# Who makes the first bf16 part of k, and in which order VectorE masks k and places q, in the attention of the second layer

## The chip, the cores and the metric

The kernel runs on the 8 cores of one Trainium2 chip. Each core computes one sequence of the batch (512 tokens of 128 features) on its own; the cores share nothing but the memory that the weights are read from. The time is that of the slowest core in microseconds (us) on the device. Five engines work side by side in a core: PE (TensorE, matrix products), DVE (VectorE), ACT (ScalarE), POOL (GpSimd) and SP, whose queue issues the transfers. An engine starts its instructions in order and they wait for each other through semaphores.

## What is computed

Four stages, each of them normed on its way in and added, normed, to the running x:

```
x = x + ln(L0_attn(ln(x)))     # attention in the frequency domain
x = x + ln(L0_ffn(ln(x)))      # 8 experts, 2 for each token, and a shared one
x = x + ln(L1_attn(ln(x)))     # causal softmax attention, 16 heads of 8 features
x = x + ln(L1_ffn(ln(x)))      # weights mixed from 8 sets, gelu
```

The change lies in the third stage, of which the reference computes

```
q = x @ Wq + bq;  k = x @ Wk + bk;  v = x @ Wv + bv
scores = (q . k + causal mask) / sqrt(8)
out = softmax(scores) @ v
```

## The kernel before

**Three bf16 parts.** q and k are wanted almost as precise as in f32, and products are taken in bf16. So each is cut into three bf16 parts: part 0 is the value with its bias, rounded to bf16; part 1 is what is left over, rounded; part 2 what is left then. All three stand in the tile `qkp` (part, q or k, token). q lies in PSUM bank 0 and k in bank 1, as 128 features by 512 tokens in f32, where PE put them with two products each (`project`, L661), one for each half of the tokens. The product of the second half counts `a_rest[q]` or `a_rest[k]` up. ACT (L444 to L448) then makes part 0 of q, part 0 of k, part 1 of q, part 1 of k, part 2 of q, part 2 of k, each with one ACTIVATE that reads the whole bank, adds the bias and writes bf16, and counts `a_part` up. Between them PE takes a part off what stands in the bank (`subtract`, L678: minus identity times the part), which lets ACT go on to the next part.

**Two uses of the parts.** The first use is a rough score, from part 0 of q and k alone, of which only the largest of each row is wanted, as the shift of the softmax. For it DVE masks q four times (`q_in_place`, one for each head of a group, L1073), and k once for each of four groups of heads: `k_in_group` 0 by DVE (L1081), 1 to 3 by ACT (L453). PE then writes banks of rough scores (`max_scores`, L684; 11 banks for each group g), and DVE takes each bank's maxima (L1110, later L1106), one bank behind the other. The first bank, (0,0), waits for `k_in_group` 0 and two masked q (`a_qm` 2), the second, (0,1), for all four (`a_qm` 4). The second use is the exact score: all parts go out to DRAM, six stores by SP (L260, in the order in which ACT makes them), and come back as tiles `Q` and `K`, with the parts side by side on 72 partitions (L267, L277), and a row with the shift (L293, after the maxima of the group). PE multiplies them (`exp_scores`, L720), ACT takes the exponentials, PE weighs `V` with them.

**The order around the change.** It is written out by hand. After the projections and the four products for `V` (L672), PE's list goes: take part 0 of q off, take part 0 of k off, rough banks (0,0) and (0,1), take part 1 of q off, take part 1 of k off, then 17 more rough banks (L788 to L793), four products on a tile of zeros, and the exact scores of group 0, which wait for their loads. So the taking off of part 1 is queued behind both first banks. DVE's list has the two first masked q, then `k_in_group` 0, then the two other masked q, then all maxima. SP's list has the six stores, the loads of group 0, the shift row of group 0.

Of the kernel before, what the change touches and what calls it, by code (L numbers as in the profile page):

```python
# [15 lines left out]
ALU = mybir.AluOpType  # L16
# [101 lines left out]
def build(nc, a, out):  # L118

    with ExitStack() as ctx:  # L120
        def sb(name, shape, dt=F32):
            return ctx.enter_context(nc.sbuf_tensor(name, shape, dt))

        def sem(name):
            return ctx.enter_context(nc.semaphore(name))

        def sems(names):
            return [sem(n) for n in names.split()]

        ps = ctx.enter_context(nc.psum_tensor("banks", [P, 8, 512], F32))  # L130


        packs, w = {}, {}
# [49 lines left out]
        qkp = sb("qkp", [P, PARTS, 2, S], BF16)  # L183
        q_in_place, k_in_group = sb("q_in_place", [P, HG, S], BF16), sb("k_in_group", [P, G, S], BF16)
# [34 lines left out]
        a_xn, a_tr, a_xT, a_v, a_qm, a_km, a_vb, a_ones = sems("a_xn a_tr a_xT a_v a_qm a_km a_vb a_ones")  # L219
        a_rest, a_part = ([sem(f"{n}_{which}") for which in "qk"] for n in ("a_rest", "a_part"))  # L220
# [180 lines left out]
        def _(act):  # L401
# [40 lines left out]
                nc.scalar.activation(xT[:, tokens], ps[:, 6 + half, tokens], ACT.Copy).then_inc(a_xT, 1)  # L442
            act.wait_ge(loaded["p6"], 16)
            for i in range(PARTS):  # L444
                for which in range(2):
                    act.wait_ge(a_rest[which], i + 1)
                    nc.scalar.activation(qkp[:, i, which, :], ps[:, which, :], ACT.Identity, bias=w["b" + "qk"[which]])\
                        .then_inc(a_part[which], 1)  # L448
# [62 lines left out]
        def _(pe):  # L511
# [270 lines left out]
            def next_maxima(n):  # L782
                for g, k in [b for _, b in zip(range(n), banks)]:
                    if g and k == SHIFT_TURN:
                        shift_turn(g - 1)
                    max_scores(g, k)
# [7 lines left out]
            for n in range(G * NEXP + 10):  # L794
                if n < G * NEXP:
                    exp_scores(*divmod(n, NEXP))
                    next_maxima(1)
                if n == NMAX * (G - 1) - LEAD + 1:
                    shift_turn(G - 1)
                for lag, key_tile in WEIGH_AFTER:  # L800
                    if n - lag == NEXP * (G - 1):
                        weigh(G - 1, key_tile)
                for g, lag in enumerate(WEIGH_TOGETHER):
                    if n - lag == NEXP * g:
                        for _, key_tile in WEIGH_AFTER:
                            weigh(g, key_tile)
                g, j = divmod(n - OUTPUTS_AFTER, NEXP)
                if j == 0 and g >= 0:
                    turn_outputs(g)
# [51 lines left out]
        def _(dve):  # L861
# [210 lines left out]
            def place_queries(v):  # L1072
                nc.vector.tensor_scalar(q_in_place[:, v, :], qkp[:, 0, 0, :], w["in_place"][:, v:v + 1], None, ALU.mult)\  # L1073
                    .then_inc(a_qm, 1)

            dve.wait_ge(a_part[0], 1)
            for v in range(HG // 2):
                place_queries(v)
            dve.wait_ge(a_part[1], 1)

            nc.vector.tensor_scalar(k_in_group[:, 0, :], qkp[:, 0, 1, :], w["in_group"][:, 0:1], None, ALU.mult)\  # L1081
                .then_inc(a_km, 1)
            for v in range(HG // 2, HG):
                place_queries(v)

# [170 lines left out]
```

## Time and profile before

| | |
|---|---|
| times of three runs | 115.7, 116.33, 118.1 us; median 116.33 us |
| the profiled execution | 116.39 us, of which 114.3 us lie between the first and the last instruction of its slowest core (core 0); 2.1 us lie around it |
| spans of the eight cores | 111.4 us (core 4) to 114.3 us (core 0); core 1 112.6 us |
| granted clock of TensorE | 0.985 to 1.000 of full speed, a mean for each core |
| busy on core 0 | PE 98.1 us (86%), DVE 72.9 us, ACT 48.7 us, POOL 39.6 us |

All times below are counted from the first instruction of the core in question. The third stage runs from about 40 us to 89 us. A row of the timeline gives start, length, engine, line, operation, what it writes and reads, the shape, how many instructions were merged into the row, and in square brackets how long the engine had been idle and who ended that. A length goes to the end of the last write, so two rows of one engine may overlap by their tails. "xT,p" are the projections of q and k (each as two rows, for f32 takes two passes), "p,xT" those of v, "qkp,minus" the taking off, "k_in_group,q_in_place" and "causal,ident" the rough banks, "Q,K" the exact scores.

### The profile page before, as it was taken

Reading aid. Unit: us, or ns where it says so; the run is one execution under the profiler, and the core shown is the slowest. Engines: PE = TensorE matmul, PEld = TensorE weight load, DVE = VectorE, ACT = ScalarE, POOL = GpSimd, SP = SyncE. Lnnn points to the kernel's source line nnn. Section 1 sums busy time; section 2 is a strip of 40 time slices with the busy share of each in tenths; the row PEclk is TensorE's granted clock in tenths of the full one; section 3 lists DMA queues with packets and bytes.
Section 4 is the critical chain, followed back from the end, with each engine's and each line's share of the span. In section 5 each row is a group of like instructions: output and inputs, shape, how many; then the busy total and the mean of one; then the engine's idle time right before and its main releaser. Section 6 shows DMA issues by size and latency. Waiting matters only on the chain.

```text
span 114.3 us, 1964 instructions; the slowest of 8 cores (111.4 to 114.3 us)
## 1 busy us (share of the span) xinstructions
PE 98.1 (86%) x672; PEld 53.4 (47%) x672; DVE 72.9 (64%) x260; ACT 48.7 (43%) x72; POOL 39.6 (35%) x95
## 2 busy tenths in 40 slices
PE   5999989899998799788598999888988987899920
PEld 2457553447884375242263265344434333553920
DVE  0442459479897819999399748914122892499281
ACT  4000550256781157910197648746795004127200
POOL 2099418640005603500026305422452477100080
PEclk9999999999999999999999999999999999999996
DMA  2999999998100005536611601500000000000003
GB/s 50 171 294 334 285 354 351 344 318 302 42 0 6 0 3 137 139 89 140 159 32 52 159 0 34 176 1 6 0 0 0 6 0 0 0 0 0 0 0 92
DMA packets 4448, 11.65 MB, mean 102 GB/s; under 512 B 677, under 2 KB 2710, under 8 KB 4183
## 3 DMA queue, kind: packets, MB, share of 16 engines
q1 hardware_dynamic: 4437, 11.53, 34.2%
q8 instruction: 5, 0.08, 0.3%
q14 instruction: 4, 0.03, 0.1%
q10 hardware_dynamic: 2, 0.00, 0.0%
HBM read 10.45 MB, written 1.05 MB: 101 GB/s over the span
## 4 chain that ended last, share of the span: by engine, by line
PE 55%; DVE 19%; DMA 7%; issue 6%; ACT 4%; POOL 4%; SPq 2%; DVEq 0%; ACTq 0%
PE banks L513 51%; DMA K<-k_parts 5%; POOL rstd L312 3%; DVE st L866 2%; DMA q_parts<-qkp 2%; DVE u L1106 2%; ACT probs L474 2%; PE banks L776 2%; PE banks L616 2%; DVE u L1039 1%; PE banks L535 1%; DVE xn L881 1%; DVE prod L918 1%; DVE mv L872 1%; DVE x L909 1%
## 5 line engine op out<-in xcount | busy, mean ns | idle before, releaser
L474 ACT ACTIVATE probs<-banks 128x1024 f32<-128x1024 f32 x20 | 19.9, 1024 | 13.7 <-PE banks L513 13.7
L513 PE MATMUL banks<-idle 128*128 128x512 bf16 x76 | 22.3, 423 | 1.8 <-DVE idle L986 1.2
L385 POOL TENSOR_SCALAR_AFFINE_SELECT probs<-probs 128x256 f32<-128x256 f32 (+1 forms) x28 | 11.8, 442 | 27.6 <-ACT probs L474 27.3
L1110 DVE TENSOR_REDUCE mx<-banks 128x2 f32<-128x512 f32 (+3 forms) x28 | 16.3, 645 | 4.6 <-PE banks L513 4.4
L513 PE MATMUL banks<-k_in_group,q_in_place 128*128 128x256 bf16 (+3 forms) x64 | 16.2, 301 | 2.6 <-DVE mx L1110 1.3
L513 PE MATMUL banks<-Q,K 73*128 73x384 bf16 (+2 forms) x64 | 13.7, 300 | 1.5 <-DMA K<-k_parts 1.3
L513 PEld LDWEIGHTS banks<-idle 128*128 128x128 bf16 x76 | 7.2, 106 | 12.2 <-issue 3.4
L319 POOL TENSOR_TENSOR ve<-mv,eps 128x2 f32<-128x2 f32 (+1 forms) x9 | 1.8, 195 | 29.1 <-DVE mv L872 29.1
L513 PEld LDWEIGHTS banks<-k_in_group,q_in_place 128*128 128x128 bf16 x64 | 5.6, 96 | 11.0 <-DVE mx L1106 3.6
L513 PE MATMUL banks<-xT,p 128*128 128x256 f32 (+2 forms) x24 | 9.5, 512 | 1.2 <-ACT xT L494 0.8
L513 PE MATMUL banks<-probs,V 128*32 128x512 f32 (+3 forms) x128 | 9.8, 437 | 0.6 <-POOL probs L385 0.6
L339 POOL TENSOR_SCALAR x<-x,shift_of 128x128 f32<-128x128 f32 x12 | 7.3, 628 | 7.1 <-DVE mx L1110 5.1
L1106 DVE CUSTOM_DVE_ANT_0 u<-banks,later 128x384 bf16<-128x384 f32 (+1 forms) x16 | 9.2, 620 | 0.5 <-PE banks L513 0.5
L513 PEld LDWEIGHTS banks<-Q,K 73*128 73x128 bf16 x64 | 5.6, 98 | 5.9 <-DMA K<-k_parts 1.8
L513 PE MATMUL banks<-causal,ident 128*128 128x128 bf16 (+1 forms) x36 | 8.1, 236 | 0.0
L1120 DVE COPY p<-banks 128x512 f32<-128x512 f32 (+1 forms) x4 | 2.1, 555 | 8.3 <-PE banks L513 8.3
L1039 DVE SCALAR_TENSOR_TENSOR u<-banks,gate 128x704 bf16<-128x704 f32 x8 | 6.8, 886 | 0.5 <-PE banks L513 0.3
L434 ACT ACTIVATE hid<-banks 128x640 bf16<-128x640 bf16 (+1 forms) x8 | 5.8, 757 | 2.2 <-PE banks L616 2.1
L312 POOL TENSOR_TENSOR rstd<-vx,minus_half 128x2 f32<-128x2 f32 x8 | 5.7, 715 | 2.2 <-DVE vx L937 2.1
L312 POOL TENSOR_TENSOR rstd<-ve,minus_half 128x2 f32<-128x2 f32 (+1 forms) x9 | 6.2, 691 | 0.7
L1149 DVE SCALAR_TENSOR_TENSOR p<-TW2T,gates,p 128x256 f32<-128x256 f32 x16 | 6.4, 476 | 0.0
L513 PEld LDWEIGHTS banks<-probs,V 128*32 128x32 f32 x128 | 3.8, 109 | 5.5 <-issue 3.0
(139 smaller groups left out, 147.0 us busy)
## 6 DMA issues: line engine op xcount, KB each, us to landing
TW1T<-in_TW1T SPq DMA_DIRECT2D x1, 2048.0 KB, 17.9
TW2T<-in_TW2T SPq DMA_DIRECT2D x1, 2048.0 KB, 23.3
p<-in_p SPq DMA_DIRECT2D x2, 704.0 KB, 9.9
Q<-q_parts SPq DMA_DIRECT2D x4, 288.0 KB
K<-k_parts SPq DMA_DIRECT2D x12, 96.0 KB
p<-in_p SPq DMA_DIRECT2D x1, 731.5 KB, 12.9
p<-in_p SPq DMA_DIRECT2D x2, 256.0 KB, 6.0
p<-in_p SPq DMA_DIRECT2D x1, 416.0 KB, 7.0
```

Source lines behind the costliest of these rows:

```text
L312: nc.gpsimd.tensor_tensor(o[:, tiles], source[:, tiles], minus_half[:, tiles], ALU.pow).then_inc(n_rstd, 1)
L339: last = nc.gpsimd.tensor_scalar(x[:, t, :], x[:, t, :], shift_of[:, t:t + 1], None, ALU.subtract)
L385: last = nc.gpsimd.affine_select(out=diagonals, in_=diagonals, pattern=[[0, diagonals.shape[1]], [1, P]], base=0, channel_multiplier=-1, c ...
L434: nc.scalar.activation(hid[:, t % 2, first:end, :], ps[:, 4 + half, :].bitcast(BF16)[:, 0:(end - first) * P].rearrange("p (c s) -> p c s", ...
L474: nc.scalar.activation(probs[:, g % 2, 2 * j:2 * j + 2, :], ps[:, bank:bank + 2, :], ACT.Exp, scale=SCALE)\
L513: return nc.tensor.matmul(o, lhsT, rhs, start=start, stop=stop, **kw)
L616: last = nc.tensor.transpose(ps[:, 4 + half, :].bitcast(BF16)[:, (c - first) * P:(c - first + 1) * P], u[:, t % 2, c * P:(c + 1) * P], ide ...
L776: last = nc.tensor.transpose(ps[:, 7, t * P:(t + 1) * P], oT[:, g % 2, t * P:(t + 1) * P], ident[:])
L1039: nc.vector.scalar_tensor_tensor(out=o, in0=ps[:, 2 * half:2 * half + 2, 0:PAIR].rearrange("p k (e n) -> p k e n", e=2), scalar=0.0, in1=g ...
L1106: nc.vector.tensor_tensor_reduce(out=u[:, n % 2, 0:width], in0=ps[:, maxima_in(n), 0:width], in1=later[:, S - width:S], scale=1.0, scalar= ...
L1110: nc.vector.tensor_reduce(out=mx[:, first:first + heads, t], in_=scores, op=ALU.max, axis=AX_X)\
L1149: added = nc.vector.scalar_tensor_tensor(out=mW2[:, cols], in0=TW2T[:, expert, cols], scalar=gates[:, expert:expert + 1], in1=before[:, cols],
```

## The change

DVE makes part 0 of k from PSUM as its first act in the third stage, with an addition of the bias, masks it at once for group 0, and only then places q, four times in a row. ACT's list loses its second cast; the other five stay in their order. PE, POOL and SP have the same instructions in the same order.

```diff
             for i in range(PARTS):
-                for which in range(2):
+                for which in range(2 if i else 1):
                     act.wait_ge(a_rest[which], i + 1)
                     nc.scalar.activation(qkp[:, i, which, :], ps[:, which, :], ACT.Identity, bias=w["b" + "qk"[which]])\
                         .then_inc(a_part[which], 1)
...
+            dve.wait_ge(a_rest[1], 1)
+            nc.vector.tensor_scalar(qkp[:, 0, 1, :], ps[:, 1, :], w["bk"], None, ALU.add).then_inc(a_part[1], 1)
+            dve.wait_ge(a_part[1], 1)
+            nc.vector.tensor_scalar(k_in_group[:, 0, :], qkp[:, 0, 1, :], w["in_group"][:, 0:1], None, ALU.mult)\
+                .then_inc(a_km, 1)
             dve.wait_ge(a_part[0], 1)
             for v in range(HG // 2):
                 place_queries(v)
-            dve.wait_ge(a_part[1], 1)
-
-            nc.vector.tensor_scalar(k_in_group[:, 0, :], qkp[:, 0, 1, :], w["in_group"][:, 0:1], None, ALU.mult)\
-                .then_inc(a_km, 1)
             for v in range(HG // 2, HG):
                 place_queries(v)
```

DVE's list where the third stage begins, behind the last instruction of the norm (L955), in the kernel before; the line is followed by operation, what it writes and reads, the columns, and the semaphores it waits for:

```order
L955 TENSOR_SCALAR xn<-x,mean_sum,rstd 128x128
L1073 TENSOR_SCALAR q_in_place<-qkp,p 128x512 [waits a_part_q,p6_loaded]
L1073 TENSOR_SCALAR q_in_place<-qkp,p 128x512
L1081 TENSOR_SCALAR k_in_group<-qkp,p 128x512 [waits a_part_k]
L1073 TENSOR_SCALAR q_in_place<-qkp,p 128x512 x2
L1110 TENSOR_REDUCE mx<-banks 128x2 [waits a_mx]
```

And in the changed one:

```order
L955 TENSOR_SCALAR xn<-x,mean_sum,rstd 128x128
L1077 TENSOR_SCALAR qkp<-banks,p 128x512 [waits a_rest_k,p6_loaded]
L1079 TENSOR_SCALAR k_in_group<-qkp,p 128x512 [waits a_part_k]
L1073 TENSOR_SCALAR q_in_place<-qkp,p 128x512 [waits a_part_q]
L1073 TENSOR_SCALAR q_in_place<-qkp,p 128x512 x3
L1111 TENSOR_REDUCE mx<-banks 128x2 [waits a_mx]
```

There are six instructions now ahead of the first maxima where there were five, the first of them reads PSUM, the second waits for the first, and all four placings of q stand behind both.

PE's list behind the projections, the same in both kernels (here from the kernel before), from the taking off of part 0 to that of part 1:

```order
L513 MATMUL banks<-qkp,minus 128x512 [waits a_part_q,minus_made]
L513 MATMUL banks<-qkp,minus 128x512 [waits a_part_k]
L513 MATMUL banks<-k_in_group,q_in_place 128x256 [waits a_qm,n_sum,a_km,causal_made]
L513 MATMUL banks<-causal,ident 128x128
L513 MATMUL banks<-k_in_group,q_in_place 128x256
L513 MATMUL banks<-causal,ident 128x128
L513 MATMUL banks<-k_in_group,q_in_place 128x128 [waits a_qm]
L513 MATMUL banks<-k_in_group,q_in_place 128x128 x3
L513 MATMUL banks<-causal,ident 128x512
L513 MATMUL banks<-qkp,minus 128x512 [waits a_part_q]
L513 MATMUL banks<-qkp,minus 128x512 [waits a_part_k]
```

Nothing moved here; the row with the second "waits a_qm" is the first product of bank (0,1), which waits for all four masked q, and the two takings off of part 1 follow it.

## Rows read from the trace of the kernel before

**Rows 1.** Chain of waits, core 0, 38 to 75 us: start, length, what.

```profile
43.50 1.32 PE banks L513 x10
44.84 0.70 ACT qkp L447
45.56 2.26 DMA q_parts<-qkp
...
47.91 0.87 SPq L267
...
49.80 5.59 DMA K<-k_parts
```

**Rows 2.** Timeline of PE, core 0, narrow windows from 40.9 to 58.5 us.

```profile
40.93 0.70 PE L513 MATMUL banks<-xT,p 128*128 128x256 f32 x2
...
41.68 0.38 PE L513 MATMUL banks<-xT,p 128*128 128x256 f32 x1
...
42.78 0.38 PE L513 MATMUL banks<-qkp,minus 128*128 128x512 bf16 x1
...
43.98 0.40 PE L513 MATMUL banks<-k_in_group,q_in_place 128*128 128x128 bf16 x4
...
44.43 0.38 PE L513 MATMUL banks<-qkp,minus 128*128 128x512 bf16 x1
...
55.76 0.38 PE L513 MATMUL banks<-Q,K 73*128 73x512 bf16 x1 [1.34 <-DMA K<-k_parts]
```

**Rows 3.** Timeline of DVE, core 0, narrow windows from 42.4 to 44.4 us.

```profile
42.52 0.35 DVE L1073 TENSOR_SCALAR q_in_place<-qkp,p 128x512 bf16<-128x512 bf16 x1 [2.56 <-ACT qkp L447]
42.78 0.35 DVE L1073 TENSOR_SCALAR q_in_place<-qkp,p 128x512 bf16<-128x512 bf16 x1
43.05 0.35 DVE L1081 TENSOR_SCALAR k_in_group<-qkp,p 128x512 bf16<-128x512 bf16 x1
...
43.57 0.35 DVE L1073 TENSOR_SCALAR q_in_place<-qkp,p 128x512 bf16<-128x512 bf16 x1
```

**Rows 4.** Timeline of ACT, core 0, narrow windows from 41 to 44 us.

```profile
41.72 0.69 ACT L447 ACTIVATE qkp<-banks,p 128x512 bf16<-128x512 f32 x1 [0.85 <-PE banks L513]
42.31 0.68 ACT L447 ACTIVATE qkp<-banks,p 128x512 bf16<-128x512 f32 x1
43.20 0.69 ACT L447 ACTIVATE qkp<-banks,p 128x512 bf16<-128x512 f32 x1 [0.21 <-PE banks L513]
```

**Rows 5.** Timeline of SP's queue, core 0, 39 to 50 us.

```profile
43.05 0.59 SPq L260 DMA_DIRECT2D k_parts<-qkp  x1
```

**Rows 6.** Chain of waits, core 1, 43 to 60 us.

```profile
45.17 7.67 DVE mx L1110 x14
...
52.89 4.99 PE banks L513 x35
```

**Rows 7.** Lines by form, DVE, core 0: busy us, mean ns, idle before.

```profile
L1039 DVE SCALAR_TENSOR_TENSOR u<-banks,gate 128x704 bf16<-128x704 f32 x8 | 6.8, 886 | 0.5 <-PE banks L513 0.3
...
L881 DVE TENSOR_SCALAR xn<-banks,mv,rstd 128x128 f32<-128x128 f32 x4 | 1.4, 398 | 0.0
L1120 DVE COPY p<-banks 128x512 f32<-128x512 f32 x2 | 1.4, 692 | 5.5 <-PE banks L513 5.5
...
L1010 DVE COPY pb<-banks 128x128 f32<-128x128 f32 x1 | 0.3, 291 | 0.6 <-PE banks L513 0.6
```

**Rows 8.** Chain of waits, core 0, whole span: two chained instructions of DVE.

```profile
24.28 0.20 DVE biased L1022
24.50 0.44 DVE ahead L1026
```

**Rows 9.** Windows, core 0: length, busy times with counts, granted clock, DMA share, GB/s.

```profile
40.00:44.00 4.00, 3.88 (x23) 2.51 (x24) 1.41 (x5) 2.45 (x5) 0.00 (x0) 1.00 0.07 17
44.00:48.00 4.00, 3.42 (x23) 1.55 (x23) 3.91 (x8) 3.56 (x7) 2.36 (x4) 1.00 0.65 180
52.00:56.00 4.00, 2.34 (x12) 0.85 (x13) 2.58 (x6) 0.00 (x0) 0.00 (x0) 1.00 0.66 144
56.00:60.00 4.00, 4.00 (x34) 2.42 (x33) 3.47 (x6) 3.15 (x4) 0.69 (x2) 1.00 0.26 75
```

**Rows 10.** Timeline of PE, core 1: products on zeros, first exact score.

```profile
53.17 1.03 PE L513 MATMUL banks<-idle 128*128 128x512 bf16 x4
54.03 0.38 PE L513 MATMUL banks<-Q,K 73*128 73x512 bf16 x1
```

## The prediction

> **What bounds the kernel now.** I began with the chain of waits of core 0, the slowest core, around the changed lines [rows 1]. It goes through ten pieces of PE from 43.50 us on, the cast of part 2 of q by ACT at 44.84, the store of that part (2.26 us to landing), the load of Q, the loads of K (5.59 us), and then the exact scores, before which PE stood still for 1.34 us [rows 2]. So the stage hangs on how early the last part of q leaves. I then asked what sets that. Part 2 cannot be cast before PE has taken part 1 off, which PE does at 44.43, straight behind the rough bank (0,1) at 43.98 [rows 2]. That bank waits for all four masked q. DVE starts the first of them at 42.52 and the last at 43.57, which ends at 43.57 + 0.35 = 43.92 [rows 3], and PE begins 0.06 us later. What ends the wait is thus DVE's row of five masks, not the cast of k on ACT. The masks follow each other every 0.26 us (42.52, 42.78, 43.05) [rows 3], so k's mask in their midst was held up by nothing either: part 0 of k was there at 42.31 + 0.68 = 42.99 [rows 4], and DVE was free at 43.05.
>
> On core 1 the chain is another one: from bank (0,2) on, 14 maxima of DVE one behind the other, 7.67 us from 45.17 to 52.84, then PE [rows 6]; its exact scores follow the products on zeros with no gap [rows 10], so the loads had landed. But this chain also begins with PE's work behind bank (0,1). Both chains therefore pass through the moment at which the fourth masked q is ready. That moment is what the change must be judged by.
>
> **The change part by part.**
>
> ACT loses one cast of 0.68 us (42.31 to 42.99) [rows 4]. Its next one, part 1 of q, starts at 43.20, when PE's taking off of part 0 (42.78 + 0.38 = 43.16) is done [rows 2, 4]. PE starts that at 42.78 because the products for V lie ahead of it, though part 0 of q was ready at 42.41. None of this moves, so the slot that comes free on ACT stays empty: gain 0. Nor is part 1 of k earlier: ACT makes it behind part 1 of q.
>
> SP's queue: the store of part 0 of k is issued at 43.05, behind that of q [rows 5]. With k ready before that it is issued at the same time: 0. The two loads behind wait for the last stores, not for this one.
>
> PE: taking part 0 of k off could start some 0.05 us earlier, right behind that of q. PE waits for masks afterwards, so 0.
>
> DVE: here is the term that counts. The five masks began at 42.52. Now a cast stands ahead of them, and k's mask waits for its end.
> - Start of the cast. k's last product ends at 41.68 + 0.38 = 42.06 [rows 2]. The hand-off from one engine to another took 0.04 us for a single wait (43.16 to 43.20). For the two instructions that also wait for the pack p6, as the new cast does, it took 41.72 - 41.63 = 0.09 on ACT and 42.52 - 42.41 = 0.11 on DVE [rows 2 to 4]. I take 0.10: start at 42.16.
> - Length of the cast. The trace has no addition of this shape out of PSUM. The plain copy of 512 columns of f32 out of PSUM took 692 ns, and at 128 columns a copy took 291 and a TENSOR_SCALAR with two scalars out of a tile 398, so 107 ns for two scalars [rows 7]. With one scalar: 692 + 54 = 0.75 us. From below it is bounded by the 0.35 us of a masked q, same columns, bf16 out of SBUF [rows 3]; from above by the 886 ns of 704 columns out of PSUM [rows 7]. The copy is the nearest row by far. End of the cast: 42.91.
> - Hand-off of DVE to itself: 24.28 + 0.20 = 24.48, next at 24.50 [rows 8]: 0.02. The masks begin at 42.93.
> - Five masks take what they took: k's first, then q's. They begin 42.93 - 42.52 = 0.41 us later, and the fourth q is ready at 43.92 + 0.41 = 44.33.
>
> The order of the masks also matters for bank (0,0), which wants k and two q. It could start at 43.05 + 0.35 = 43.40 before; now the second q ends about 42.93 + 2 x 0.265 + 0.35 = 43.81. That bank takes PE less than the 0.5 us until the fourth q is ready, so it adds nothing to the 0.41.
>
> In the Trainium skill (VectorE: DVE Perf Modes, the section on the TRN2 errata) a PSUM-source operation is priced at 120 cycles plus one for each column at 0.96 GHz. That would be an estimate of 658 ns here, and a sum of 0.32 instead of 0.41; the copy's 692 ns lies 34 ns above it, and I keep to the row.
>
> Bounds of the term: with the cast at 0.35 and a hand-off of 0.04 the masks begin at 42.47, which is 0.05 earlier than now; with 0.89 and 0.11 they begin at 43.08, 0.56 later. So -0.05 to +0.56, and +0.41 taken.
>
> What lies behind shifts with it. Bank (0,1), the taking off of part 1, the cast and store of part 2, the loads, and on the other cores the chain of maxima are each started by what is ahead of them. No transfer or load with a fixed time of its own is waited for in this stretch, so I see no slack that would take the 0.41 us up. PE's wait of 1.34 us on core 0 is no slack: it ends with the loads, which come later by the same amount.
>
> Sum: 116.39 + 0.41 = 116.8 us for the profiled execution. That one lies 0.06 above the median of the runs (116.33), so against the median it is 116.7 us. This is 0.35% more than before, and about 2% is what a measurement of this kernel can tell from no change: the forecast is no change that can be told.
>
> **The rivals.**
>
> A: *the masks are not late.* If DVE adds out of PSUM at the speed of its bf16 masks (0.35 us), the masks start within 0.05 us of before, and the time is 116.3. The Trainium skill (ScalarE: Activation LUTs, Rules for kernel authors) sends additions and multiplications from ScalarE to VectorE, as up to about three times faster in bf16. What speaks against it in the rows: a copy of f32 out of PSUM took DVE 692 ns, and the cast that it takes over took ACT 684 [rows 4, 7]. The same time would come out if the 0.41 were lost in the scatter of the loads. Chance 0.15.
>
> B: *the loads of group 0 get worse.* They are issued 0.4 us later, and with them the shift row and group 1's loads behind them. Core 0 paid 1.34 us for loads that had landed in time on core 1 [rows 2, 10], so their length scatters by more than a microsecond. If the slowest core loses as much once more, the time is 116.7 + 1.3 = 118.0. Against it: nothing in the sizes, the number or the order of the transfers changes, and all issues move together. Chance 0.06.
>
> C: *the clock, on the side of slower.* PE idles ahead of the first two rough banks for about 0.4 us more. If the granted clock then fell from 2.4 to 1.2 GHz over one such stretch as 44 to 48 us, whose 3.42 us of PE would take twice as long [rows 9], the time would be 116.7 + 3.4 = 120.1. It decides from the first window with a clock under 1.00 behind the banks. Against it: the clock stayed at 1.00 through the stretch from 52 to 56 us, where PE was busy for only 2.34 of 4 us, and the one behind [rows 9]. The extra gap is a third of that one. Chance 0.02.
>
> D: *the earlier k pays,* through something that the rows don't show, by more than 2%. The whole of the five masks and the cast takes under 3 us, and the path through them can gain at most 0.05. Chance 0.02.
>
> **How the numbers follow.** The forecast has 0.75, A 0.15, B 0.06, C 0.02, D 0.02. The likeliest case gives 116.7. Slower by over 2% (118.7 and more) is C alone, 0.02; faster by over 2% (under 114.0) is D, 0.02; within 2% the rest, 0.96. For the range: A without the cast's cost is 116.3, and the lowest of the three runs lies 0.6 below the median, so 115.7 at the bottom; at the top the bound of +0.56 gives 116.9, and B reaches 118.0, of which I take in most, 117.8.
>
> **What would show it.** In the changed profile: the cast (L1077) starts 0.1 us behind the last product of k and lasts 0.70 to 0.80 us; k's mask starts within 0.03 us of its end. The fourth masked q ends about 2.3 us behind that product, against 43.92 - 42.06 = 1.86 before. PE's taking off of part 1 of q moves from 44.43 - 42.06 = 2.37 us behind that product to 2.78, and the store of part 2 with it, while part 1 of q is still cast 1.14 us behind the product. From there to the end of the core nothing but the scatter of the loads should differ. I am wrong if the cast is far shorter, if PE no longer waits for the fourth q, or if the delay is there at part 2 and gone at the first exact score.

## The result

| | before | changed |
|---|---|---|
| median of six runs | 116.01 us (115.46 to 118.10) | 117.42 us (116.88 to 118.14) |
| the profiled execution | 116.39 us | 118.14 us |
| its slowest core, first to last instruction | 114.3 us (core 0) | 116.1 us (core 5) |
| ratio, 95% interval | | 1.014, 1.0088 to 1.0193 |

The ratios in this document leave out runs more than 1.5% above the fastest of the same kernel, as disturbed, while medians are of all runs. The changed kernel is slower by 1.4%, which is inside the 2% that count as no change, but the interval does not reach down to the 0.35% of the forecast. The median, 117.42 us, lies 0.7 above the forecast 116.7 and inside its range of 115.7 to 117.8. So two questions are open: is the 0.41 us there, and where does the rest come from?

**The 0.41 us is there.** On the slowest core of the changed kernel the chain of waits now goes through VectorE. Columns: start, length, what.

```profile
42.30 0.76 DVE qkp L1077
43.09 0.35 DVE k_in_group L1079
43.44 0.80 DVE q_in_place L1073 x3
44.24 1.16 PE banks L513 x10
45.42 0.70 ACT qkp L447
46.13 2.24 DMA q_parts<-qkp
...
50.46 5.04 DMA K<-k_parts
```

Cast, mask of k and placed queries stand in it ahead of the pieces of [rows 1]. The timeline of the same core, first PE around them, then VectorE (start, length, engine, line, operation, shapes, idle time before and its releaser):

```profile
41.60 0.59 PE L513 MATMUL banks<-xT,p 128*128 128x256 f32 x2
...
44.22 0.27 PE L513 MATMUL banks<-k_in_group,q_in_place 128*128 128x256 bf16 x1 [0.71 <-DVE q_in_place L1073]
...
44.55 0.40 PE L513 MATMUL banks<-k_in_group,q_in_place 128*128 128x128 bf16 x4
...
45.00 0.38 PE L513 MATMUL banks<-qkp,minus 128*128 128x512 bf16 x1
```

```profile
42.30 0.75 DVE L1077 TENSOR_SCALAR qkp<-banks,p 128x512 bf16<-128x512 f32 x1 [2.21 <-PE banks L513]
43.09 0.35 DVE L1079 TENSOR_SCALAR k_in_group<-qkp,p 128x512 bf16<-128x512 bf16 x1
...
44.14 0.35 DVE L1073 TENSOR_SCALAR q_in_place<-qkp,p 128x512 bf16<-128x512 bf16 x1
```

k's last product ends at 41.60 + 0.59 = 42.19. Counted from there: the cast starts at 0.11 and lasts 0.75; the fourth query is ready at 2.30 (before 43.92 - 42.06 = 1.86); bank (0,1) starts at 2.36 (before 1.92); part 1 of q is taken off at 2.81 (before 2.37) [rows 2, 3]. Everything behind is 0.44 us later.

**A measure for each core.** For what follows I took, on each of the eight cores of a profile, the time from the last turn of normed tokens ahead of the projections ("ident,xn", just ahead of [rows 2]) to the first exact score, and the time from there to the core's end. Cores that do not wait for their loads give the first one sharply. On the changed kernel's core 0, with that turn at 38.06, PE goes from the products on zeros into the exact scores without a gap:

```profile
51.87 1.03 PE L513 MATMUL banks<-idle 128*128 128x512 bf16 x4
...
52.73 0.38 PE L513 MATMUL banks<-Q,K 73*128 73x512 bf16 x1
```

That is 52.73 - 38.06 = 14.67 us. Core 1 of the kernel before has its turn at 39.79 and its first exact score at 54.03 [rows 10], so 14.24. The difference is 0.43 us.

**The rest is not in that stretch.** From the first exact score to the end seven of the eight cores before took 58.5 to 58.6 us, and one (core 3) 60.2. Of the changed kernel five took 58.5 to 58.6, three (cores 2, 4 and 5) 60.2 to 60.3. The spans and mean granted clocks of the changed kernel's cores show which:

```profile
core 0: 111.3 us, clock 0.995
...
core 2: 113.3 us, clock 0.985
core 3: 114.1 us, clock 0.991
core 4: 113.0 us, clock 0.985
core 5: 116.1 us, clock 0.985
```

And these are windows of one microsecond on core 5, in the last stage (window, length, busy times with counts, then granted clock, DMA share and GB/s):

```profile
98.00:99.00 1.00, 0.91 (x12) 0.85 (x14) 0.39 (x3) 0.00 (x0) 0.00 (x0) 0.99 0.00 0
99.00:100.00 1.00, 1.00 (x8) 0.39 (x12) 0.93 (x5) 0.00 (x0) 0.00 (x0) 0.50 0.00 0
100.00:101.00 1.00, 1.00 (x11) 0.26 (x6) 1.00 (x3) 0.00 (x0) 0.00 (x0) 0.50 0.00 0
101.00:102.00 1.00, 1.00 (x8) 0.00 (x0) 1.00 (x4) 0.00 (x0) 0.00 (x0) 0.50 0.00 0
102.00:103.00 1.00, 1.00 (x8) 0.51 (x5) 1.00 (x3) 0.37 (x2) 0.00 (x0) 0.80 0.00 0
```

The clock is granted at 0.50, so 1.2 GHz, for a stretch of over 3 us while PE is busy throughout, and the core loses 60.2 - 58.55 = 1.65 us. The kernel before has the same on its core 3, which was not the slowest one:

```profile
96.00:97.00 1.00, 0.91 (x10) 0.66 (x13) 0.66 (x4) 0.00 (x0) 0.00 (x0) 0.91 0.00 0
97.00:98.00 1.00, 1.00 (x8) 0.27 (x4) 0.96 (x5) 0.00 (x0) 0.00 (x0) 0.50 0.00 0
```

The slowest cores of the two profiled executions thus differ by 1.8 us (116.1 to 114.3) mostly because one had the half-clock stretch and the other had not (60.24 and 58.58 us behind the first exact score). The turn came 0.13 us later (40.15 and 40.02), and between turn and first exact score they are nearly equal (15.68 and 15.74): the 0.43 us of the change are there, but this core waited 0.5 us less for its loads (0.84 and 1.34). The open question is whether the change brings the stretch about.

### The profile page after: what moved, and what is told of

Its sections match the earlier page's. It is cut to its first block, busy times and chain, and to the rows that moved or that the text cites. A ratio compares the mean times of both kernels' runs of the same rounds, so it can differ in the third digit from the quotient of the medians.

```text
span 116.1 us, 1964 instructions; the slowest of 8 cores (111.3 to 116.1 us)
## 1 busy us (share of the span) xinstructions
PE 99.8 (86%) x672; PEld 53.7 (46%) x672; DVE 73.8 (64%) x261; ACT 48.0 (41%) x71; POOL 39.4 (34%) x95
## 4 chain that ended last, share of the span: by engine, by line
PE 55%; DVE 21%; issue 6%; DMA 6%; ACT 4%; POOL 4%; SPq 2%; DVEq 0%; ACTq 0%
PE banks L513 50%; DMA K<-k_parts 4%; POOL rstd L312 3%; DVE st L866 2%; DMA q_parts<-qkp 2%; DVE u L1107 2%; ACT probs L474 2%; PE banks L776 2%; PE banks L616 2%; DVE u L1039 1%; PE banks L535 1%; DVE xn L881 1%; DVE prod L918 1%; DVE mv L872 1%; DVE x L909 1%
```

## The experiments

"Unhindered" is the time from the turn to the first exact score on cores that did not wait for their loads. Where runs are compared, all kernels of a group ran on the same chip: the first three sections on one, the later ones on another.

### The changed kernel again

No edit.

> The changed kernel once more. The profiles show it 0.43 us behind the kernel before from the first transposes of the third stage to the first exact score (14.67 us against 14.24 on cores that did not wait for their loads), and three of its eight cores (against one) with a stretch of some 3.3 us at 1.2 GHz in the last stage, on which the time from the first exact score to the end was 60.2 instead of 58.55 us. Theory P (placing): only the 0.43 us belong to the change, and the share of cores with the slow stretch is the same in both kernels; then the ratio here is 1.004 and the cores with a mean clock of 0.985 are as many in the runs before as in these. Theory C (clock): the change brings the slow stretch to more cores; then the ratio stays near 1.014 and the changed kernel has more than twice as many cores at 0.985. Theory L (loads): the later loads land later by more than the 0.43 us; then PE's wait at the first exact score is over 1.3 us in the median of the cores, against 0.5 before.

Six more runs: median 117.90 us (117.03 to 118.03), ratio 1.0115 (1.0046 to 1.0185) to 29 runs of the kernel before. Unhindered 14.68. Theories P and C part on the share of cores with the stretch. A mean clock of 0.985 or less marks it well: in the ten profiles of this document all ten cores so marked have it, each beginning 43.1 to 43.6 us behind the first exact score, and no other core has. (Means of 0.987 to 0.999 come from a clock of 0.50 at the very end, behind PE's last work.) With this group and the later ones there are 52 runs of the kernel before, with 95 of 416 cores so marked (0.23), and 12 of the changed one, with 23 of 96 (0.24). Theory C, which wanted more than twice the share, falls; 12 runs don't exclude a smaller shift. So does L fall: beyond the unhindered time the cores waited for their loads 0.35 us in the median here and 0.76 in the first profile of the changed kernel, 0.60 before; over 1.3 was asked for. But the ratio that P expected (1.004) was not met: it lies just outside the interval.

Part of that lies in which runs are compared: the ratio counts 18 of the 29 runs of before and all of the changed kernel's, whose fastest run is itself later. With all runs kept, the medians are 116.82 (52 runs) and 117.69 us (12 runs), 0.87 apart. The mean over single cores, which no longest-of-eight stretches, is 112.77 us on the 272 cores of the runs of before that the ratios count and 113.22 on the changed kernel's 96, 0.45 apart, where 0.43 was expected from the profile. But that choice drops the longest runs of one kernel only. Over all 416 cores of before the mean is 113.05, 0.17 apart, and without two runs of over 123 us it is 112.96, 0.26 apart. Whole runs thus put the change's cost at 0.2 to 0.9 us and no closer; it is the stretch from turn to first exact score that gives 0.43.

### Products on zeros in the last stage, before and changed

```diff
-WARM_TURN = ((1, 2), (1, 2), (1, 0))
+WARM_TURN = ((1, 2), (1, 2), (1, 2))
-WARM_GATES = (2, 0)
+WARM_GATES = (3, 1)
```

PE had these gaps there (core 0 before, timeline of PE):

```profile
95.01 0.70 PE L513 MATMUL banks<-xT,p 128*128 128x256 f32 x2 [0.32 <-ACT xT L494]
...
96.40 0.70 PE L513 MATMUL banks<-xT,p 128*128 128x256 f32 x2 [0.47 <-ACT xT L494]
...
97.75 0.61 PE L513 MATMUL banks<-hsum,p 128*128 128x1 f32 x4 [0.22 <-ACT p L498]
```

> The kernel before with four more products on zeros in the last stage: two behind the second turn of the normed tokens, one behind the gate's first product, one behind the gates, where PE stood still for 0.47, 0.22 and 0.3 us. If idle time of PE there is what the slow stretch follows, no core shows a clock of 0.985, and the slowest core is some 1.0 us faster than before in the median (ratio 0.990). If the slow stretch has another cause, the share of cores at 0.985 stays, and the ratio is 1.000 to 1.003.

> The changed kernel with the same four products. Theories P and C both: without the slow stretch it is 0.43 us behind e2 (ratio to e2 1.004), so about 0.994 of the kernel before. Theory L: it stays over 1 us behind e2. If the products do not take the slow stretch away, the ratio to the kernel before is that of e1.

On all 16 cores of the two profiles the time from the first exact score to the end is 58.6 to 58.7 us; no 60.2 is left. In 24 runs 3 of 192 cores have a mean clock of 0.985 or less, against 0.23 of the cores without the edit. Core 4 of the first of them (window, length, busy, clock):

```profile
97.00:101.00 4.00, 4.00 (x32) 2.13 (x32) 2.94 (x11) 0.74 (x4) 0.00 (x0) 1.00 0.00 0
101.00:105.00 4.00, 3.93 (x12) 1.67 (x12) 4.00 (x11) 1.90 (x4) 0.00 (x0) 1.00 0.00 0
```

So the stretch follows gaps of PE that are filled here, and it goes away at a price of some 0.08 us (58.64 for 58.56). The medians of 12 runs each are 116.37 and 116.83 us: where the stretch cannot blur it, the change costs 0.46 us by the medians and 0.59 by the mean over single cores (112.56 and 113.15). Both agree with 0.43 within their scatter, which is some tenths of a microsecond. The ratios to the kernel before are 0.996 (0.9903 to 1.0016) and 1.0015 (0.9968 to 1.0062). The gain of 1.0 us that I expected of the first was not met: it is about 0.5 in the medians, and its interval reaches past 1. The second missed its 0.994 in the same way. I take it that where the slowest core no longer has the stretch, another one is nearly as slow by the scatter of its first stages (turns between 38.0 and 40.2 us) or its loads (waits of up to 1.7 us); no run isolates this.

### The order alone

ACT casts both again; VectorE masks k first and then places q four times (here against the changed kernel):

```diff
-                for which in range(2 if i else 1):
+                for which in range(2):
...
-            dve.wait_ge(a_rest[1], 1)
-            nc.vector.tensor_scalar(qkp[:, 0, 1, :], ps[:, 1, :], w["bk"], None, ALU.add).then_inc(a_part[1], 1)
```

> The order of the change alone: ACT makes part 0 of k as before, VectorE masks k first and then places q four times. Theory P: the five masks begin when ACT's cast of k is done (42.99 on the trace before) instead of at 42.52, so 0.5 to 0.55 us later, and the first exact score of an unhindered core lies 14.75 us behind the first transposes (14.24 before, 14.67 changed): a little slower than the change. Rival: what costs is VectorE reading PSUM, not its order; then this kernel is as the kernel before, 14.24.

Unhindered 14.83 (cores 0 and 1); median 117.65 us, ratio 1.0065 (1.0017 to 1.0112). VectorE reads no PSUM for this, and the kernel is 0.59 us late at the first exact score, 0.16 later than the change. On core 1 (turn at 38.30) VectorE waits for ACT's second cast:

```profile
41.39 0.35 DVE L1077 TENSOR_SCALAR k_in_group<-qkp,p 128x512 bf16<-128x512 bf16 x1 [3.14 <-ACT qkp L447]
...
53.13 0.38 PE L513 MATMUL banks<-Q,K 73*128 73x512 bf16 x1
```

The rival (the price is PSUM) falls: the new order costs time without it. What this kernel pays is the wait for ACT's later cast of k, which the changed kernel does not have, so its 0.59 us are not a part of the change's 0.43. The expectation was 14.75. ACT's cast of k ended at 41.28 on this core and the mask started at 41.39; the 0.08 more are the hand-off of an instruction that waits for two semaphores, which the forecast had used but this expectation had not.

### The cast alone

The cast of k on VectorE, then the order of before: two q, k, two q (against the kernel before).

```diff
-                for which in range(2):
+                for which in range(2 if i else 1):
...
+            dve.wait_ge(a_rest[1], 1)
+            nc.vector.tensor_scalar(qkp[:, 0, 1, :], ps[:, 1, :], w["bk"], None, ALU.add).then_inc(a_part[1], 1)
             dve.wait_ge(a_part[0], 1)
             for v in range(HG // 2):
                 place_queries(v)
             dve.wait_ge(a_part[1], 1)
```

> The cast of k on VectorE alone, with the order of before behind it: cast, two q, mask of k, two q. Theory P: only the hand-off of VectorE to itself is saved, so the masks begin 0.32 us later than before instead of 0.43, and an unhindered core stands at 14.56 us. Rival, that the change pays for k's mask standing ahead of q's: 14.24.

Unhindered 14.55 and 14.57 (cores 3 and 2): 0.32 us late, as P had it, and not the 14.24 of its rival. (The one run took 117.18 us.) The first q starts while the cast's tail is still being written, on core 2 at 42.49 against a cast from 41.82 to 42.57:

```profile
41.82 0.75 DVE L1077 TENSOR_SCALAR qkp<-banks,p 128x512 bf16<-128x512 f32 x1 [2.21 <-PE banks L513]
42.49 0.61 DVE L1073 TENSOR_SCALAR q_in_place<-qkp,p 128x512 bf16<-128x512 bf16 x2
```

So of the change's 0.43 us the cast makes 0.32, and the other 0.11 come with a mask that must wait for the cast right ahead of it: in the changed kernel that mask starts 0.04 us behind the cast's end, here the first q 0.08 ahead of it.

### Two casts

```diff
             dve.wait_ge(a_rest[1], 1)
+            nc.vector.tensor_scalar(xTb[:], ps[:, 1, :], w["bk"], None, ALU.add)
             nc.vector.tensor_scalar(qkp[:, 0, 1, :], ps[:, 1, :], w["bk"], None, ALU.add).then_inc(a_part[1], 1)
```

> The changed kernel with one more cast of the same shape by VectorE ahead of its cast of k, out of the same bank into a tile that nobody reads. If what is put ahead of the masks is paid in full up to the first exact score (theory P), an unhindered core has its first exact score 0.67 us later than the changed kernel, 15.34 us behind the first transposes of the third stage (changed 14.67, before 14.24), since two casts in a row overlap by their 0.09 us of tail. Rival: the changed kernel's 0.43 us come from the wait between cast and mask or from the order, and a further cast is partly hidden: under 15.1.

Against the changed kernel. Unhindered 15.33 and 15.34 (cores 2 and 6), in one run of 117.47 us. The dose is paid in full, 0.66 us for the 0.67 between two casts' starts:

```profile
42.09 0.75 DVE L1077 TENSOR_SCALAR xTb<-banks,p 128x512 bf16<-128x512 f32 x1 [2.21 <-PE banks L513]
42.76 0.74 DVE L1078 TENSOR_SCALAR qkp<-banks,p 128x512 bf16<-128x512 f32 x1
43.53 0.35 DVE L1080 TENSOR_SCALAR k_in_group<-qkp,p 128x512 bf16<-128x512 bf16 x1
```

### Part 1 of q taken off earlier

If the fourth query holds up the late parts because PE's taking off of part 1 is queued behind bank (0,1), it can be moved ahead of that bank; ACT has made part 1 of q by then.

```diff
-            next_maxima(2)
-            for which in range(2):
-                subtract(1, which)
+            next_maxima(1)
+            subtract(1, 0)
+            next_maxima(1)
+            subtract(1, 1)
```

> The kernel before, but PE takes part 1 of q off between the rough banks (0,0) and (0,1), not behind both. Part 2 of q is then cast and stored some 0.45 us earlier, and the loads of group 0 with it; bank (0,1) comes 0.2 us later. If cores whose loads are late hang on the last store (the chain of waits), their first exact score comes 0.3 to 0.45 us earlier, while unhindered cores, which hang on the maxima, stay at 14.2 to 14.3 us. Ratio 0.996 to 1.000. Rival: all cores hang on the masks and bank (0,1) alone, then hindered and unhindered cores are 0.1 to 0.2 us later.

Core 5, PE, between the two banks:

```profile
43.69 0.27 PE L513 MATMUL banks<-k_in_group,q_in_place 128*128 128x256 bf16 x1
...
43.98 0.39 PE L513 MATMUL banks<-qkp,minus 128*128 128x512 bf16 x1
44.20 0.39 PE L513 MATMUL banks<-k_in_group,q_in_place 128*128 128x128 bf16 x4
...
44.64 0.38 PE L513 MATMUL banks<-qkp,minus 128*128 128x512 bf16 x1
```

The load of Q is issued 7.51 to 7.65 us behind the turn, before 7.86 to 7.97: some 0.35 us earlier. Unhindered cores stay at 14.26, so the rival (all cores 0.1 to 0.2 us later) falls. Ratio 0.9955 (0.9919 to 0.9991), median 115.88 us of 12 runs against 116.65: a small gain over the kernel before, well inside the 2% that count as no change. Not all of it need be the edit's: fewer cores had the half-clock stretch here (14 of 96) than in the 23 runs of before on this chip (47 of 184), and the mean over the cores without it is 112.30 against 112.58 us, 0.28 apart. That hindered cores are earlier by 0.3 to 0.45 us can't be read from one profile, since waits for the loads scatter by 1.5 us: beyond 14.24 the eight cores waited 0.36 us in the mean here, 0.56 before.

> e7 with the four products on zeros of e2 in the last stage. Both edits act in different places, so they should add: no core with the slow stretch, the first exact score of hindered cores 0.3 to 0.45 us earlier. Mean of all runs some 0.8 to 1.1 us below that of the kernel before, 0.2 to 0.4 below e2. Should e7 not gain, this is e2.

Ratio 0.9931 (0.9894 to 0.9969), median 115.57 us of 13 runs against 116.65 of the kernel before on that chip. All eight cores of the profile end 58.6 to 58.7 us behind their first exact score, and unhindered ones stand at 14.25. The interval lies below 1, though by less than the 2% that count; the changed kernel was not run beside it. The mean of all runs is 116.12 us, 1.2 below the 117.33 of the kernel before (0.8 to 1.1 was expected), but it holds one run of 123.17 us and the other two runs of over 123. It is 0.2 below the mean of the kernel before with the gaps filled, on another chip, at the lower end of the 0.2 to 0.4 expected and inside the scatter. So that the two edits add is likely and not shown.

## Why the prediction was right or wrong

**The sum** was right in size and in nearly all its parts. The cast: start 0.11 us behind the product (taken 0.10), 0.75 long (0.75), hand-off to k's mask 0.04 (0.02, and "within 0.03" was asked), fourth query ready 2.30 us behind the product (2.27), part 1 taken off at 2.81 (2.78), first exact score 0.43 later (0.41). The choice between rows decided this: the copy out of PSUM plus the price of one scalar, not the mask of the same width. The estimate from the Trainium skill's figure (VectorE: DVE Perf Modes, the section on the TRN2 errata), 658 ns, was some 90 ns under the 0.75 us of the trace; the measurement decides.

**The step of the two banks** was off, and that it did no harm was luck. Bank (0,0) starts 2.03 us behind the product, not at the 1.79 that the prediction's own numbers give (second q at 43.81 and a hand-off of 0.04), and 0.25 us after the second query. PE meets this bank with its waits one behind the other: first for the queries (L693), then for k's mask and the causal tile (L697), then it loads the weights (PEld; PEldq is the queue of that part). In the changed kernel (core 5) the second query ends at 43.97, and both waits are still to be gone through:

```profile
L693 PEldq EVENT_SEMAPHORE  x1: 51/51/51, 44.0 to 44.0; - x1
L697 PEldq EVENT_SEMAPHORE  x1: 51/51/51, 44.1 to 44.1; - x1
44.19 0.10 PEld L513 LDWEIGHTS banks<-k_in_group,q_in_place 128*128 128x128 bf16 x1 [0.99 <-issue]
```

Before, k's mask came last, at 43.39, when the wait for the queries lay behind PE since 43.2, and the load of the weights began at 43.47, 0.08 us later. So the new order of the masks has a price here that the sum lacked. Bank (0,0) keeps PE until 44.55, and 44.55 is also when the fourth query (44.49) lets bank (0,1) start: the two ends fall together, and the 0.2 us of room that the prediction had between them was used up.

**"ACT's free slot is worth nothing"**: right. Part 1 of q is cast 43.34 - 42.19 = 1.15 us behind the product, before 1.14 [rows 4].

**Rival A** (cast as quick as a mask) fell by the row of the cast, 0.75 us. **Rival B** (worse loads) fell by the waits on the eight cores. ACT takes 0.69 us for the same cast. The Trainium skill (ScalarE: Activation LUTs, Rules for kernel authors) sends additions to VectorE with a figure for bf16; for this source, f32 in PSUM, the trace shows the move to be no gain.

**The size of the whole** is where the prediction fell short, though its range held. I expected the time of the slowest core to move by the 0.41 us of the stage, 0.35%. The runs moved by 1.4% and 1.15%. The prediction took the clock only between 40 and 60 us, where it is 1.00, and priced a fall there at 0.02 (rival C). But core 3 of the kernel before already ran at half the clock for over 3 us at 97 us, and its mean clock of 0.985 was among the figures before. With 0.23 of cores so, the slowest core of a run has the stretch, by that mark, in 36 of the 52 runs of before and 10 of the 12 of the changed kernel, and a few runs can differ by more than the change. The step that failed is the one from one core's delay to the slowest core's time: the sum had no term for the half-clock stretch, 1.65 us on whichever core has it.

**What stays open.** The share of cores with the stretch is nearly equal in both kernels, and with the gaps filled the change costs 0.46 us by the medians. Without that the medians of all runs differ by 0.87. I take the 0.4 us in between for scatter, since the means over single cores differ by 0.17 to 0.45 only, but that is argued, not shown; six and six runs can't tell 0.4 us where the runs of one kernel on one chip spread from 115.58 to 119.71. What makes the loads of group 0 land up to 1.7 us later on some cores was not tried either.

## What to carry to other kernels

A cast moved to the engine that makes the next operands is free only if it fits into that engine's idle time ahead of work that others wait for; here VectorE idled, but for 0.4 us only between "k is there" and its own critical row of masks, and the cast took 0.75. Before reordering what an instruction waits for, look at the order in which its engine goes through the waits: the one that now comes last may be the first in line. Moving one product of PE ahead of the wait for those masks brought the loads 0.35 us forward; how much of the small gain in time is due to it, the runs leave open. Before forecasting a time of the slowest of eight cores, look through each core's whole span for stretches of lower clock: a mean below that of the other cores is a sign of one that will decide single runs.

## What the runs showed of the hardware

- Half-clock stretches (0.50 granted, over 3 us, 1.65 us lost) came on 0.23 of the cores of the kernel before, in the profiles always at the same place, behind a part of the last stage where PE had gaps of 0.2 to 0.5 us. With four products on zeros in these gaps 3 of 192 cores had a mean clock that low.
- A TENSOR_SCALAR of 512 columns of f32 out of PSUM with one scalar per partition took 0.75 us on VectorE; the second of two in a row began 0.67 us behind the first. The instruction behind it started 0.08 us before its end if it did not need its result, and 0.03 to 0.04 us after its end if it did.
- An instruction of ACT or VectorE that waits for another engine and for a second semaphore started 0.09 to 0.11 us behind the event, with one wait 0.04 us. A bank of PE with several waits started 0.25 us behind the event when the first wait in its line ended last, and 0.10 us (43.39 to 43.50) when a later one did.
